# Causal attention with its order planned anew, and the diagonal probabilities cleared by GpSimd

**Profile.** How to read it: one execution, slowest core, us unless ns; L and a number is a source line. 1 busy time by engine, 2 the same in 40 slices (tenths; PEclk the granted TensorE clock), 3 DMA queues, 4 the chain that set the end, 5 groups by cost and what they waited for, 6 DMA issues and landing times. The chain is left out here.

```text
span 1238.0 us, 24959 instructions
## 1 busy us (share of the span) xinstructions
PE 1048.0 (85%) x9222; PEld 743.0 (60%) x9226; DVE 765.5 (62%) x2447; ACT 618.2 (50%) x1200; POOL 134.7 (11%) x213
## 2 busy tenths in 40 slices
PE   4797777889969659999999568888898769999996
PEld 2475734545648348999999333223233249999996
DVE  6895427987353566555555468899985145666552
ACT  2454352466634325554543336577776634555441
POOL 3243312112001000000000111110111000000000
PEclk9898987999989779999999769899999969999998
DMA  4104055200040200000000370010000000000001
GB/s 99 27 2 141 1 180 181 56 5 6 4 141 1 69 1 1 2 1 1 1 2 1 104 248 10 3 54 3 3 4 4 1 1 1 1 2 1 1 1 35
DMA packets 51501, 43.25 MB, mean 35 GB/s; under 512 B 6155, under 2 KB 48632, under 8 KB 51384
## 3 DMA queue, kind: packets, MB, share of 16 engines
q1 hardware_dynamic: 48312, 40.86, 11.2%
q0 software_dynamic: 3072, 0.80, 0.3%
HBM read 26.18 MB, written 14.02 MB: 32 GB/s over the span
## 5 line engine op out<-in xcount | busy, mean ns | idle before, releaser
L1713 DVE SCALAR_TENSOR_TENSOR r_z<-ps,r_comb,r_z 128x128 f32<-128x128 f32 x512 | 159.4, 341 | 170.3 <-issue 136.9
L1488 PEld LDWEIGHTS ps<-e_w,r_ht 128*128 128x128 f32 x2048 | 247.7, 192 | 10.9
L1488 PE MATMUL ps<-e_w,r_ht 128*128 128x128 f32 x2048 | 248.5, 275 | 0.0
L1571 ACT ACTIVATE r_ht<-ps 128x1024 f32<-128x1024 f32 x128 | 129.7, 1023 | 178.5 <-PE ps L1488 176.6
L1488 PE MATMUL ps<-r_xs,e_w 128*128 128x512 f32 x768 | 212.2, 412 | 0.0
L1273 DVE TENSOR_REDUCE cb_mx<-ps 128x2 f32<-128x1024 f32 (+1 forms) x192 | 173.4, 951 | 17.8 <-PE ps L1011 15.6
L1488 PEld LDWEIGHTS ps<-r_xs,e_w 128*128 128x128 f32 x768 | 137.5, 192 | 23.4
L1011 PE MATMUL ps<-ks,qs 61*128 61x512 bf16 (+4 forms) x672 | 97.9, 315 | 8.8 <-DVE cb_mx L1273 7.0
L1257 ACT ACTIVATE xt<-ps 128x512 f32<-128x512 f32 (+4 forms) x192 | 81.7, 477 | 46.3 <-PE ps L1011 44.4
L1257 ACT ACTIVATE xn<-ps 128x512 f32<-128x512 f32 (+4 forms) x192 | 82.4, 482 | 43.0 <-PE ps L1011 41.2
L1011 PE MATMUL ps<-qs,ks 64*128 64x128 bf16 (+4 forms) x840 | 95.9, 275 | 5.9 <-ACT xt L1257 2.2
(11 more groups left out here) (320 smaller groups left out, 1603.0 us busy)
## 6 DMA issues: line engine op xcount, KB each, us to landing
f_w<-in_L_ffn_w SPq DMA_DIRECT2D x16, 512.0 KB, 7.6
qs<-scratch SPq DMA_DIRECT2D x64, 96.0 KB, 2.4
ks<-scratch SPq DMA_DIRECT2D x64, 96.0 KB, 2.4
scratch<-ab_mixed SPq DMA_DIRECT2D x8, 384.0 KB, 3.2
scratch<-cb_mixed SPq DMA_DIRECT2D x8, 384.0 KB, 3.1
scratch<-ab_mixed SPq DMA_DIRECT2D x8, 256.0 KB, 3.5
scratch<-cb_mixed SPq DMA_DIRECT2D x8, 256.0 KB, 3.6
x<-n_L_attn_a_hidden_states SPq DMA_DIRECT2D x4, 256.0 KB, 3.8
```

The costliest lines, as they stand in the source:

```text
L1488: mm = lambda o, l, r, a=True, z=True: pe.matmul(o, l, r, start=a, stop=z)
L1571: act.activation(ht[:, k % HBUF, :, :], ps[:, 2 * (k % 2):2 * (k % 2) + 2, :], ACT.Silu).then_inc(h_ready, 1)
L1713: dve.scalar_tensor_tensor(z[:, ti, :], ps[:, 4 + k % 2, P * i:P * i + P], comb[:, n % 2, i, e // EG, e % EG:e % EG + 1], z[:, ti, :], ALU ...
```

**Old kernel.**

| | us |
|---|---|
| median of three runs | 1239.3 (1239.18 to 1240.32) |
| the profiled execution, its time | 1239.71 |
| the profiled execution, its span | 1238.0 |
| TensorE busy (PE) | 1048.0, 85% |
| VectorE busy (DVE) | 765.5, 62% |
| ScalarE busy (ACT) | 618.2, 50% |
| GpSimd busy (POOL) | 134.7, 11% |

**Reference program.**

```python
# layer 0, x: [2, 1024, 128]
qkv = x @ w_qkv + b_qkv
scores = jnp.einsum('bhqd,bhkd->bhqk', q, k) * HEAD_DIM ** (-0.5)
scores = jnp.where(mask, -jnp.inf, scores)   # heads 0..3: i < j; the others: i < j or i - j > 32
w = jax.nn.softmax(scores, axis=-1)
ctx = jnp.einsum('bhqk,bhkd->bhqd', w, v)
x = x + ctx @ w_out + b_out
# layer 1: the same with i < j masked for all 16 heads
```

**Patch.** A class `Plan` makes the order in place of the loop before. Each event takes the free banks with the lowest planned time from a set, and waits for the last user of just those banks; once no maxima are left, exponentials and outputs may take the banks of the maxima too. There are seven probability buffers instead of six, chosen by the plan. Weighted sums of 384 queries or more are made in two pieces. Keys of a row of queries in the second half are halved evenly between two maxima instead of 512 and the rest. For full heads the scores under the exponential are no longer masked: GpSimd sets the upper triangle of the diagonal block of the probabilities to zero by `affine_select`, after the exponential, and the weighted sum waits for that. VectorE now only negates the turned maxima, and GpSimd splits them into three parts. From the fifth chunk on the transfers of the maxima into `qs` are issued by SyncE instead of GpSimd. The exponentials and weighted sums of the first batch may begin when values of two quarters are there, instead of all four.

```diff
-PTS = 6
-SLOTS, E_BANKS, O_BANKS = 2, (4, 5, 6), (7,)
+PTS_OWN = 3
+PTS = PTS_OWN + 4
 RING = 6
-N_TABLES = 31
+Q_ORDER = (0, 1, 2, 3)
+N_TABLES = 28
...
         rows += [(g.eye[:, e, :], ALU.not_equal, 1.0, HALF * d, [[-1, P]], 1),
-                 (g.mask_q[:, e, :], ALU.is_ge, MASKED, HALF * d, [[-1, P]], 1),
-                 (g.mask_k[:, e, :], ALU.is_ge, MASKED, -HALF * d, [[1, P]], -1)]
+                 (g.mask_q[:, e, :], ALU.is_ge, MASKED, HALF * d, [[-1, P]], 1)]
...
+def max_keys(q, kc):
+
+    n = P * (q + 1) // (q // 4 + 1)
...
+class Plan:
...
+    SPLIT = 384
+    FOR_MAX, FOR_EXP, FOR_LATE, FOR_PV, WINDOW = -1000, -550, -400, (-2500, -2000, -300, 3500, 3500, 3500, 3500, 3500), 100
+    TURN, SPLIT_MAX, CLEAR = 6700, 2100, 620
...
+    def choose(self):
+        self.transfer()
+        options = []
+        only_exps = not self.units
+        pairs = ((0, 1), (2, 3)) if self.turned_at or self.n_front < 5 * NC else ((0, 1), (2, 3), (4, 5))
+        single = (3, 2, 1, 0)
+        exp_banks = (4, 5, 6) if not only_exps else (4, 5, 6, 2, 1, 0)
+        out_banks = (7,) if not only_exps else (7, 3)
+        if not self.turned_at:
+            single = (6, 7, 5, 4, 3, 2)
+            pairs = ((0, 1), (2, 3))
...
+        if self.steps and self.steps[0][1] in self.turned_at:
+            two = sorted((self.bank_at[b], b) for b in exp_banks)[:2]
+            usable = range(PTS) if self.n_front == 5 * NC else range(PTS - 2 if ("v", 1) in done else PTS_OWN)
+            at, pt = min((self.pt_at[j], j) for j in usable)
+            if at < 1e12:
+                options.append((max(self.turned_at[self.steps[0][1]], two[1][0], at - 400), self.act + self.FOR_EXP, ("exp", [two[0][1], two[1][1]], pt)))
+        if self.jobs and (self.n_front == 5 * NC or ("v", 1) in done and self.chunks[self.jobs[0][1][1][1]][1] == 0):
+            ready, ev, *_ = self.jobs[0]
+            if ev[2]:
+                at, bank = self.free(out_banks)
+                ready = max(ready, at)
+            waiting = self.waiting_steps
+            spare = sum(at < 1e12 for at in self.pt_at)
+            options.append((ready, self.pe + self.FOR_PV[min(spare, 7)], ("pv",)))
+        start = max(self.pe, min(o[0] for o in options))
+        ready, _, what = min((o for o in options if o[0] <= start + self.WINDOW), key=lambda o: o[1])
+        self.place(ready, what)
...
+    def score(self, ready, banks, pt):
...
+        if self.is_diagonal(st):
+            self.pool = max(self.pool, end + self.HOP) + self.CLEAR
+            end = self.pool
+            self.events.append(("clear", st, pt, 2 * n + 2))
+            self.n_clear += 1
+            self.cleared[n] = self.n_clear
+        self.pt_at[pt] = 1e12
+        self.read_by[n] = pt
+        self.n_step += 1
+        if not self.steps or self.steps[0][1] != k:
+            self.last_step[gi] = n
+        if st[0] == "win" or st[3] == 1:
+            pos = st[2] - 4 * c if st[0] == "win" else st[2]
+            last = not self.steps or self.steps[0][1] != k
+            pieces = ((BANK - each, BANK),) if st[0] == "win" or each < self.SPLIT else ((BANK - each, BANK - each // 2), (BANK - each // 2, BANK))
+            for j, piece in enumerate(pieces):
+                self.jobs.append((end + self.HOP, (self.n_job, st, pos == 0 and j == 0, n), j == len(pieces) - 1, last, piece))
+                self.n_job += 1
...
-        pt_own = t("pt", [P, PTS - 4, 2 * BANK])
-
-        pts = ([pt_own[:, j, :] for j in range(PTS - 4)] + [g.xn[:, 8 * j:8 * j + 8, :].rearrange("p t d -> p (t d)") for j in range(2)]
-               + [g.xt[:, 2 * BANK * j:2 * BANK * j + 2 * BANK] for j in range(2)])
+        pt_own = t("pt", [P, PTS_OWN, 2 * BANK])
+
+        pts = ([pt_own[:, j, :] for j in range(PTS_OWN)]
+               + [a for j in range(2) for a in (g.xn[:, 8 * j:8 * j + 8, :].rearrange("p t d -> p (t d)"),
+                                                g.xt[:, 2 * BANK * j:2 * BANK * j + 2 * BANK])])
...
+        plan = Plan(chunks, is_win, max_units, exp_steps)
...
+            def split_maxima(k):
+                pool.wait_ge(a_used, use_of["turn", k] + 1)
                 if k:
-                    pool.wait_ge(max_stacked, 32 * k)
+                    pool.wait_ge(max_stored, 16 * k)
+                pool.tensor_copy(np3[:, k % 2, 0, :], top[:, k % 2, :]).then_inc(max_step, 1)
+                pool.wait_ge(max_step, 5 * k + 1)
+                pool.tensor_tensor(nr[:, :], top[:, k % 2, :], np3[:, k % 2, 0, :], ALU.subtract).then_inc(max_step, 1)
+                pool.wait_ge(max_step, 5 * k + 2)
+                pool.tensor_copy(np3[:, k % 2, 1, :], nr[:, :]).then_inc(max_step, 1)
+                pool.wait_ge(max_step, 5 * k + 3)
+                pool.tensor_tensor(nr[:, :], nr[:, :], np3[:, k % 2, 1, :], ALU.subtract).then_inc(max_step, 1)
+                pool.wait_ge(max_step, 5 * k + 4)
+                pool.tensor_copy(np3[:, k % 2, 2, :], nr[:, :]).then_inc(max_step, 1)
+                pool.wait_ge(max_step, 5 * k + 5)
                 pool.dma_start(scratch_max[k].rearrange("r p q -> p r q"), np3[:, k % 2, :, :]).then_inc(max_stored, 16)
-                pool.wait_ge(max_stored, 16 * k + 16)
-                by_head = scratch_max[k].rearrange("r (h o i) q -> o r h (i q)", o=2, i=4)
-                for odd in range(2):
-                    at = HALF * odd + ROW_MAX
-                    pool.dma_start(qs[at:at + 3, gi % RING, :, cols(c)], by_head[odd]).then_inc(max_stacked, 16)
-            pool.wait_ge(max_stacked, 32 * len(chunks))
+                if k < NG:
+                    join_maxima(pool, k)
+
+            def clear(st, pt, exps):
+
+                at = P * st[2] - BANK * chunks[st[1]][3]
+                block = pts[pt].rearrange("p (o q) -> p o q", o=2)[:, :, at:at + P]
+                pool.wait_ge(exped, exps)
+                pool.affine_select(out=block, in_=block, compare_op=ALU.is_ge, fill=0.0, base=0, pattern=[[0, 2], [1, P]],
+                                   channel_multiplier=-1).then_inc(cleared, 1)
+
+            for kind, *rest in plan.events:
+                if kind == "a" and rest[1][0] == "turn":
+                    split_maxima(rest[1][1])
+                elif kind == "clear":
+                    clear(*rest)
...
-                    diag = kb >= 4 * c
-                    if diag:
-                        mask(banks, off, g.mask_k, ((1, 0, P), (0, 0, HALF)))
                     for odd in range(2):
                         rows = rows_of(odd, HALF)
                         mm(ps[:, banks[odd], off:BANK], ks[rows, r, pair, P * kb:P * kb + P], qs[rows, r, pair, q0:BANK * c + BANK],
-                           not diag, True, skip_group_check=True).then_inc(scored, 1)
-
...
+                if n in plan.cleared:
+                    pe.wait_ge(cleared, plan.cleared[n])
...
-                        dve.wait_ge(max_stored, 16 * (k - 1))
-                    top = ps[0:GH * 4, bank, 0:P]
-                    dve.tensor_scalar(np3[:, k % 2, 0, :], top, -1.0, None, ALU.mult).then_inc(max_step, 1)
-                    dve.wait_ge(max_step, 3 * k + 1)
-                    dve.scalar_tensor_tensor(nr[:, :], top, -1.0, np3[:, k % 2, 0, :], ALU.mult, ALU.subtract).then_inc(a_used, 1)
-                    dve.wait_ge(a_used, u + 1)
-                    dve.tensor_copy(np3[:, k % 2, 1, :], nr[:, :]).then_inc(max_step, 1)
-                    dve.wait_ge(max_step, 3 * k + 2)
-                    dve.tensor_tensor(np3[:, k % 2, 2, :], nr[:, :], np3[:, k % 2, 1, :], ALU.subtract).then_inc(max_step, 1)
+                        dve.wait_ge(max_step, 5 * (k - 1))
+                    dve.tensor_scalar(top[:, k % 2, :], ps[0:GH * 4, bank, 0:P], -1.0, None, ALU.mult).then_inc(a_used, 1)
```

More of the change, by code:

```diff
@@ L794, in finish @@
[L794 to L893, removed]
-                if last_of_chunk:
-                    last_step[gi] = nstep - 1
-                    if (b == 0) == (c == 1):
-                        chunk_end[gi] = act_at
-            else:
-                _, ev, last_of_chunk, cost = pvs.pop(0)
-                schedule.append(ev)
-                pe_at += 60 + cost
-                ndone = ev[5] + 1
-                if last_of_chunk:
-                    k = ev[2][1]
-                    gi, b, gr, c = chunks[k]
-                    schedule.append(("o", ev[3], k, ev[1] + 1))
-                    out_of[b, c] = ev[3]
-                    act_at = max(act_at, pe_at + LATENCY) + 600
-                    kept_at = act_at + 80
-                    if k % NG == NG - 1:
-                        late += [(kept_at, x) for x in finish(b, range(4 * c, 4 * c + 4))]
@@ L941, in causal_attention @@
-        merges, n_merged = {}, 0
-        for k, (gi, b, gr, c) in enumerate(chunks):
-            n_merged += c == 1 and not is_win(gr)
-            merges[k] = n_merged if c == 1 and not is_win(gr) else 0
+        plan = Plan(chunks, is_win, max_units, exp_steps)
```

(120 more changed lines are left out.)

410 lines of the change are left out of this document (311 added, 99 removed).

**Effect.** Faster: a run takes 3.9% less time than it did.

The median fell from 1239.24 us (before, 4 runs, 1236.59 to 1240.32) to 1188.36 us (4 runs, 1186.51 to 1196.19), 50.9 us less: 0.9605 of the time before, 95% interval 0.9559 to 0.965. Run once more as a base for three other kernels, the kernel after took 1187.99 us against 1240.39 us, 0.9579 (0.9556 to 0.9602).

A forecast was written before the change was run, and what follows sets the result against it. It took VectorE to pace the second attention stage and TensorE to hold the first's end; about 10 us steady part, 15 tail and 7 first stage made 32 us, so 1207 us, between 1187 and 1233.

The forecast's parts named there:

- The sum: Both causal attention stages: about 10 us steady part, about 15 us tail, about 7 us first stage; together 32 us.
- Freely chosen banks: Second attention stage: with a seventh probability buffer, they hide most of the 128 added GpSimd clears; no separate gain.
- the two pieces: Weighted sums made in two pieces leave the columns as they were; no gain or loss counted.
- VectorE was to set the pace: Second attention stage, 880 to 920 us: VectorE, busy 35.85 of 40 us, holds the pace by its search for maxima.
- the steady part: Second attention stage, the part held by VectorE: moving three of four vector operations per turn wins only about 10 us.
- The TensorE time freed of the masks: Second attention stage: without mask_k matmuls exponentials follow the maxima, and about 15 of 40 us of tail go.
- nearly idle: GpSimd in the second attention stage, busy 4.96 of 40 us, takes 128 clears, most of them hidden.
- The rival that the prediction named: Clears and waits enter the chain from exponential to weighted sum, ScalarE waits for buffers; 1255 us, chance of slower 0.10.
- Its 0.3 us a step, 48 us: The rival's size: 160 diagonal steps at a net 0.3 us are 48 us, eating the 32 and adding 16.
- The first attention stage was to win about 7 us: TensorE holds that stage's end; a quarter of its mask work is there, about 7 us, nearly all on the path.

**Why the prediction was right on the time and wrong on the cause.**

The prediction was 1207 us, between 1187 and 1233; it measured 1188.36 us. Direction and range held, the latter barely. The sum was 32 us and the kernel gained 50.9. All of the 32 us came from work moved off TensorE and VectorE, and putting either back in the changed kernel lost nothing; that the sum had the right sign was luck as far as its reasons go.

The main cause of the gain is the new order, above all which PSUM banks each event may take (the ones that come free first, and three more for the exponentials once no maxima are left), and not the masks. With the order of the change and the masks put back on TensorE in place of the clears the kernel took 1183.36 us (0.9532 of before), nothing lost against 1188; with GpSimd's clears alone in the old order it took 1269.43 us, 27.5 us slower than before. Undoing one part of the order each in the changed kernel (about 1188 us): banks in rotation again, in the tail too, 1219.62 us, 31.6 us lost; weighted sums in one piece 1201.23 us, 13 lost; the front part in four banks and ahead of all maxima 1199.07 us, 11 lost; the split of the maxima back on VectorE 1186.69 us, nothing lost. The first three sum to 56 us, a little over the gain; they need not add up, as each was undone alone. Each of these kernels also makes its list of the order anew, so each figure is that of a part together with the order that `Plan` finds without it.

In what follows a stage is cut in three: the part up to its first search for maxima, the stretch of the maxima up to the last search, and the tail, in which the exponentials and weighted sums that are left are made.

Point by point:

- The step that failed: the new order was put at nothing. Freely chosen banks were to hide most of the clears and no more, the two pieces to leave the columns as they were, and the start of the stages had no term at all. The runs have 31.6, 13 and 11 us for banks, pieces and the earlier start.
- VectorE was to set the pace, so that the steady part wins only about 10 us, by the vector operations moved to GpSimd. VectorE was busy 35.85 of 40 us in the steady part, and TensorE 35.27. The stretch of the maxima in the second stage shrank by 24.6 us: VectorE was busy 14.9 us less in it, 11.6 us of that the three operations moved, and stood still 9.7 us less. But the move is not what paid. With the operations back on VectorE (763.7 us busy against 741.7) the time did not move, the maxima took 5.6 us more and the tail 7.0 us less. As that also took 53.7 us of work off GpSimd, it shows that the move as a whole brought nothing, and not that VectorE has room; that the end hangs on TensorE and ScalarE in the tail, where VectorE has little to do, fits this and is argued.
- The TensorE time freed of the masks was to let the exponentials follow, so that 15 us of the tail go. The tail of the second stage went from 46.3 to 47.7 us. Taking the masks out was worth 15.1 us (1203.14 against 1187.99 us, both with clears), for 41.4 us of matmuls when counted by themselves. With clears in both kernels, the 33.2 us of mask matmuls in the second stage (the prediction counted some 30.5) raised TensorE's busy time there by only 10.8 us (246.3 against 235.5), so most of them ran beside other matmuls, and the stage by 10.1 us.
- GpSimd was called nearly idle, and the seventh buffer and free banks were to hide most of the clears. They did not: with the masks in both, clears cost 19.8 us (1203.14 against 1183.36). GpSimd was idle for most of the time, but in its queue the clears stood behind transfers whose landing it waits for, 2.2 to 3.2 us each at the start of the second stage. `Plan` reckons with that and puts weighted sums later: at one place there a buffer was cleared by 727.3 us, the weighted sum that reads it began at 731.75 us, with scores for five searches of maxima in between, and ScalarE stood still for 5.31 us. In the whole stage TensorE waited only 0.2 us for GpSimd. The rival that the prediction named, clears in the chain from exponential to weighted sum, was real, by the order around the clears in the new kernel and by waits in the old one (12.2 us of TensorE's in the second stage). Its 0.3 us a step, 48 us, was too much for the new order (19.8 us), and it did turn the old order's time to slower. What it lacked was that the rest of the change would carry the time anyway.
- The first attention stage was to win about 7 us, by masks that are gone. It gave 12.4 us, of which 10.1 in the part ahead of the first maximum, which the prediction left at zero in both stages. There the front part of the kernel after uses six banks instead of four and lets maxima in between. The masks were 8.2 us of matmuls in this stage, a fifth of them and not a quarter, and with masks back and no clears the stage took 170.4 us against 171.4.
- Weighted sums in two pieces were to leave the columns as they were. They do, yet it is no neutral step: TensorE's busy time on them rose from 127.1 to 141.6 us, and the kernel still gained 13 us by it. With one piece TensorE was idle 41.7 us of the second stage, with two 29.2.

The account that the runs leave: before, TensorE was idle 54.0 of the 298.7 us of the second stage; after, 29.2 of 265.4 us. 24.8 of the 33.3 us gained there are that idle time, and 8.5 us are less busy time. Putting the rotation of banks back, with no more banks for exponentials in the tail, raised the idle time from 29.4 to 40.2 us and, at a granted clock of 0.87 in the tail instead of 1.00, the busy time from 235.5 to 243.6 us: the tail took 72.6 us instead of 47.8. Its first 50.1 us were at full clock, with ScalarE busy 75% against 88% in the kernel after.

What stays open: how the 31.6 us of the banks divide between the choice in the steady part and the three more banks for exponentials once the maxima are done (in the second stage the tail was 24.8 us longer with both undone and the maxima 7.0 us shorter, so most of the loss there points to the latter); what the seventh buffer, the even halves of the keys, the transfers on SyncE and the priorities of `Plan` are worth, which no run isolated; and how the cost of the clears divides between the order made around them, the standing still and the granted clock.

**What to carry to other kernels.**

Where two engines are both near 90% busy, neither share tells which one the end hangs on; put back a known amount of work on one of them and see whether the end moves, and look at what the same edit takes off another engine. Before moving small work to an idle engine, read what its queue waits for: an engine that waits for landings between its instructions is not free, however idle it is. When order and resources are planned, which banks a step may take can be worth more than the work that is removed, and cutting a long step in two can pay although it adds work. Where a planner makes the order from its own estimates, every edit changes the order too: to price one part alone, keep the list fixed.

**What the runs showed of the hardware.**

The granted clock fell where TensorE had stood still. In the kernel after, in six stretches of 10 us from 695 us on (the first maxima of the second stage), it was 0.74, 0.50, 0.56, 0.78, 0.84 and 0.87, with TensorE busy 6.57, 7.00, 9.59, 6.92, 6.91 and 9.31 us. With the masks back and no clears it was 0.75, 0.50, 0.89, 1.00, 1.00 and 1.00, with 6.57, 7.16, 9.93, 8.57, 8.84 and 8.24 us busy. Looked at more finely, the kernel after had 0.63 from 720 to 725 us, with TensorE busy all of the 5 us, 1.00 from 725 to 730, with TensorE busy only 2.67 us, and 0.56 from 730 to 735. At the lower of the two levels the same matmuls last longer: those of the weighted sum over 256 columns took 634 ns between 715 and 725 us and 379 ns between 765 and 865 us, at 1.00. With the clears alone in the old order the granted clock was 0.88 over the 254 us of the maxima, where the kernel before had 0.95. So a gap can cost twice. The Trainium skill, page "TensorE: Matmul & The Clock Gate", section "Part 1: The HAM clock gate", says that the lower clock is the default and that activity of the array releases the higher one, 1.2 and 2.4 GHz. The trace agrees: 0.50 to 0.87 of full clock where TensorE had stood still, 1.00 after it had been kept at work. That the masks as such keep the clock up was not borne out: masks and clears together took 1203.14 us and had 0.93 in the maxima, as much as the kernel after with 0.92.

The landing of the transfer of maxima (16 x 3 x 128 bf16, 12 KB) that GpSimd waited for took 2.2 to 3.2 us from the end of its issue. The Trainium skill, page "DMA: Bandwidth & Descriptors", section "Anatomy of one DMA — SWDGE (gpsimd) path", gives about 2.0 us as the fixed part of any transfer from GpSimd, whatever its size; the trace agrees with that as the larger part of it.
